# A time-major LSTM recurrence written out in 256 steps, its gated sums on VectorE

## What was changed

The 256 steps are written out on every engine, with no loop. Each h is written into one time-major history of 256 steps (`states`) in place of the ring, and `states` is also the matmul operand of the next step; its lower 64 partitions are also the source of the zero writes to the row buffer. The difference of the two logit weights is formed ahead, so one matmul gives the logit difference. VectorE does the compare and multiply, the scan, and two multiply-adds that build the mixed history (prefix minus suffix shares plus h, by batch row and then time), each in a step of its own; ScalarE carries the last sum of a group. The steps with k % 8 = 0 get three warmers in place of two. GpSimd does nothing in the recurrence. `lstm_output` multiplies the mixed history by a matrix (`mixer`): twice the identity over 16 rows that hold each batch row's total times `bw_att`, chosen by a one-hot block under the history; that block is written by ScalarE in the first attention. In the diff, from `group_steps` on, only lines that are new or stay are shown; they stand in place of the bodies of `lstm` and `lstm_output` above.

```diff
-STEPS = 32
...
-        self.hist = late[0:C, 0:T]
+        self.states = late[:, 0:T]
+        self.mixed = late[0:C + s.B, T:2 * T]
...
-        self.ring = sb("ring", [P, RING, B])
+        self.h0 = sb("h0", [P, B])
+        self.mixer = sb("mixer", [C + B, C])
+        self.diag = sb("diag", [C, C])
...
-    for l in range(2):
-        link(nc.vector.tensor_scalar(m.wlinb[:, l, :], m.ones[0:C, 0:C], m.wlin[:, l:l + 1], None, ALU.mult))
+    link(nc.vector.tensor_tensor(m.wline[:], m.wlin[:, 1:2], m.wlin[:, 0:1], ALU.subtract))
+    link(nc.vector.tensor_scalar(m.wlinb[:], m.ones[0:C, 0:C], m.wline[:, 0:1], None, ALU.mult))
+    link(nc.vector.tensor_tensor(m.blin[:, 2:3], m.blin[:, 0:1], m.blin[:, 1:2], ALU.subtract))
+    link(nc.vector.tensor_scalar(m.mixer[0:C, :], m.ident[0:C, 0:C], 2.0, None, ALU.mult))
+    link(nc.vector.tensor_scalar(m.diag[:], m.ident[0:C, 0:C], m.fwbw[:, 1:2], None, ALU.mult))
...
+            if layer == 0:
+                one_hot = m.ident[C:C + s.B, C:C + s.B].unsqueeze(2).to_broadcast([s.B, s.B, s.L])
+                nc.scalar.copy(m.mixed[C:C + s.B, :].rearrange("c (b t) -> c b t", b=s.B), one_hot)
...
+    def group_steps(g):
+        return slice(g * AHEAD * B, (g + 1) * AHEAD * B)
+    def logit_sums(g):
+        return m.bank[6 + g % 2][0:C, 0:AHEAD * B]
+    def by_row(t):
+        return t.rearrange("c (t b) -> c b t", b=B)
     with nc.Block() as block:
+        def project(k):
             for q in range(4):
+                nc.tensor.matmul(gate_bank(q, k)[0:C, 0:AHEAD * B], m.wi[:, q * C:(q + 1) * C],
+                                 m.xseq[:, k * B:(k + AHEAD) * B], start=True, stop=False, skip_group_check=True)
+        def logits(g):
+            nc.tensor.matmul(logit_sums(g), m.wlinb[:], m.states[0:C, group_steps(g)], start=True, stop=True,
+                             skip_group_check=True).then_inc(lined, 1)
         @block.tensor
         def _(pe):
+            project(0)
+            for k in range(L):
+                if k > 0:
+                    pe.wait_ge(hidden, k)
+                h = m.states[:, (k - 1) * B:k * B] if k > 0 else m.h0[:]
+                for q in range(4):
+                    nc.tensor.matmul(gate_sums(q, k), m.wh[:, q * C:(q + 1) * C], h,
+                                     start=False, stop=True, skip_group_check=True).then_inc(summed, 1)
+                if k % AHEAD == 0 and k > 0:
+                    logits(k // AHEAD - 1)
+                if k % AHEAD == AHEAD - 1:
+                    if k + 1 < L:
+                        project(k + 1)
+                else:
+                    for w in range(WARMERS - 1 if k % AHEAD == 0 else WARMERS):
+                        nc.tensor.matmul(gate_bank(w % 3, k + AHEAD)[0:C, :], m.ones_b[:, 0:C], m.mask[:, 0:512],
+                                         start=True, stop=True, skip_group_check=True)
+            pe.wait_ge(hidden, L)
+            logits(groups - 1)
         @block.scalar
         def _(act):
+            def carry(g):
+                act.wait_ge(scanned, g + 1)
+                nc.scalar.copy(m.add[:, :, 0:1], m.sums[:, :, AHEAD:AHEAD + 1]).then_inc(carried, 1)
+            for k in range(L):
+                act.wait_ge(summed, 4 * k + 1)
+                nc.scalar.activation(m.forget[:], gate_sums(0, k), ACT.Sigmoid).then_inc(forgot, 1)
+                act.wait_ge(summed, 4 * k + 2)
+                nc.scalar.activation(m.factors[:, :, 1], gate_sums(1, k), ACT.Sigmoid).then_inc(entered, 1)
+                act.wait_ge(summed, 4 * k + 3)
+                nc.scalar.activation(m.terms[:, :, 0], gate_sums(2, k), ACT.Tanh).then_inc(entered, 1)
+                act.wait_ge(summed, 4 * k + 4)
+                nc.scalar.activation(m.emit[:], gate_sums(3, k), ACT.Sigmoid)
+                act.wait_ge(celled, k + 1)
+                nc.scalar.activation(m.tanc[:], m.cells[:, :, 1], ACT.Tanh).then_inc(tanned, 1)
+                if k % AHEAD == 3 and k > AHEAD:
+                    carry(k // AHEAD - 1)
         @block.vector
         def _(dve):
+            def weigh(g):
+                dve.wait_ge(lined, g + 1)
+                nc.vector.scalar_tensor_tensor(out=m.add[:, :, 1:], in0=by_row(logit_sums(g)), scalar=m.blin[:, 2:3],
+                                               in1=by_row(m.states[0:C, group_steps(g)]), op0=ALU.is_gt,
+                                               op1=ALU.mult).then_inc(weighted, 1)
+            def scan(g):
+                dve.wait_ge(weighted, g + 1)
+                if g > 0:
+                    dve.wait_ge(carried, g)
                 flat = lambda t: t[:].rearrange("c b t -> c (b t)")
                 nc.vector.tensor_tensor_scan(flat(m.sums), flat(m.keep), flat(m.add), 0.0, ALU.mult, ALU.add).then_inc(scanned, 1)
+            def add_prefix(g):
+                dve.wait_ge(scanned, g + 1)
+                nc.vector.scalar_tensor_tensor(out=mixed3[:, :, g * AHEAD:(g + 1) * AHEAD], in0=m.sums[:, :, 0:AHEAD],
+                                               scalar=m.fwbw[:, 2:3], in1=by_row(m.states[0:C, group_steps(g)]),
+                                               op0=ALU.mult, op1=ALU.add).then_inc(added, 1)
+            def add_suffix(g):
+                dve.wait_ge(added, g + 1)
+                now = mixed3[:, :, g * AHEAD:(g + 1) * AHEAD]
+                nc.vector.scalar_tensor_tensor(out=now, in0=m.sums[:, :, 1:], scalar=m.fwbw[:, 3:4], in1=now,
+                                               op0=ALU.mult, op1=ALU.add).then_inc(mixed, 1)
+            beside = {1: weigh, 2: scan, 3: add_prefix, 4: add_suffix}
+            for k in range(L):
+                dve.wait_ge(forgot, k + 1)
+                nc.vector.tensor_tensor(m.terms[:, :, 1], m.forget[:], m.cells[:, :, 1], ALU.mult).then_inc(entered, 1)
+                dve.wait_ge(entered, 3 * k + 3)
+                nc.vector.tensor_tensor_scan(m.cells[:].rearrange("c b t -> c (b t)"), m.factors[:].rearrange("c b t -> c (b t)"),
+                                             m.terms[:].rearrange("c b t -> c (b t)"), 0.0, ALU.mult, ALU.add).then_inc(celled, 1)
+                dve.wait_ge(tanned, k + 1)
+                nc.vector.tensor_tensor(m.states[0:C, k * B:(k + 1) * B], m.emit[:], m.tanc[:], ALU.mult).then_inc(hidden, 1)
+                if k >= AHEAD and k % AHEAD in beside:
+                    beside[k % AHEAD](k // AHEAD - 1)
+            for step in (weigh, scan, add_prefix, add_suffix):
+                step(groups - 1)
+            dve.wait_ge(mixed, groups)
         @block.sync
         def _(sp):
+            count = (s.ROWS - s.RULE_ZEROS) * C // C // 4
+            quarters = m.rows_in.ap()[s.RULE_ZEROS:s.ROWS, :].rearrange("(q p r) c -> q p (r c)", p=C, q=4)
+            for q in range(4):
+                sp.dma_start(quarters[q], m.states[C:P, 0:count]).then_inc(emptied, 16)
+            sp.wait_ge(emptied, 4 * 16)
 def lstm_output(nc, m, s):
+    C, B, NT = s.C, s.B, s.NT
+    totalled, shared, mixed = m.sem("lout_totalled"), m.sem("lout_shared"), m.sem("lout_mixed")
     norm = Norm(m, s, m.h, "ln_attn1")
     groups = NT // GROUP
+    totals = m.bank[7][0:B, 0:C]
     with nc.Block() as block:
         @block.tensor
         def _(pe):
+            nc.tensor.matmul(totals, m.sums[:, :, AHEAD], m.diag[:], start=True, stop=True).then_inc(totalled, 1)
+            pe.wait_ge(shared, 1)
+            for g in range(groups):
+                for j in range(GROUP):
+                    t = g * GROUP + j
+                    ins = nc.tensor.matmul(m.bank[g][:, j * C:(j + 1) * C], m.mixed[:, t * P:(t + 1) * P], m.mixer[:], start=True, stop=True)
+                ins.then_inc(mixed, 1)
         @block.vector
         def _(dve):
             link = Link(dve, m)
             having = lambda g: 0 <= g < groups
+            dve.wait_ge(totalled, 1)
+            nc.vector.tensor_copy(m.mixer[C:C + B, :], totals).then_inc(shared, 1)
+            for n in range(groups + 2):
+                if having(n):
+                    dve.wait_ge(mixed, n + 1)
+                    hg = m.h[:, tiles_of(n), :]
+                    link(nc.vector.tensor_tensor(hg, hg, m.bank[n][:].rearrange("p (j c) -> p j c", j=GROUP), ALU.add))
+                    norm.open(nc, link, n)
+                if having(n - 1):
+                    norm.close(nc, dve, n - 1)
+                if having(n - 2):
+                    norm.finish(nc, dve, link, n - 2, scale=False)
         @block.scalar
         def _(act):
```

More of the change, by code:

```diff
@@ L26 @@
 TURN = 4
-STEPS = 32
 AHEAD = 8
-RING = 2 * AHEAD
 GROUP = 8
@@ L226, in __init__ @@
         self.wlin = sb("wlin", [C, 2])
-        self.wlinb = sb("wlinb", [C, 2, C])
-        self.blin = sb("blin", [C, 2])
+        self.wline = sb("wline", [C, 1])
+        self.wlinb = sb("wlinb", [C, C])
+        self.blin = sb("blin", [C, 3])
         self.fwbw = sb("fwbw", [C, 4])
         self.xseq = sb("xseq", [C + 1, T + AHEAD * B])
-        self.ring = sb("ring", [P, RING, B])
```

(101 more changed lines are left out.)

7 lines of the change are left out of this document (removed).

## What the kernel has to compute

```python
def step(carry, xp):
    h, c = carry
    gates = xp + h @ W_hh.T
    i, f, g, o = jnp.split(gates, 4, axis=-1)
    c = jax.nn.sigmoid(f) * c + jax.nn.sigmoid(i) * jnp.tanh(g)
    h = jax.nn.sigmoid(o) * jnp.tanh(c)
    return ((h, c), h)
...
lstm_out = _lstm(x, W_ih, W_hh, b_ih, b_hh)                  # 16 x 256 x 64
logits = jnp.einsum('bth,lh->btl', lstm_out, W_lin) + b_lin  # two logits
g = argmax(logits, axis=-1)[..., None]                       # 0 or 1
w = g * lstm_out
inc = jnp.cumsum(w, axis=1)
prefix = inc - w
suffix = inc[:, -1:, :] - inc
return 2.0 * lstm_out + prefix * fw_att + suffix * bw_att
```

## Baseline

| quantity | value |
|---|---|
| time, median of 3 runs | 1122.63 us (1121.4 to 1123.15) |
| the profiled execution: span, first to last instruction | 1109.9 us |
| its mean granted TensorE clock | 0.818 |
| PE busy | 783.5 us, 71% |
| DVE busy | 542.5 us, 49% |
| ACT busy | 368.8 us, 33% |
| POOL busy | 370.4 us, 33% |
| first and last write of h in the recurrence | 344.31 us, 765.10 us |
| end of the output stage's last VectorE operation | 794.79 us |

### Its profile

How to read it: one execution, slowest core, us unless ns; L and a number is a source line. 1 busy time by engine, 2 the same in 40 slices (tenths; PEclk the granted TensorE clock), 3 DMA queues, 4 the chain that set the end, 5 groups by cost and what they waited for, 6 DMA issues and landing times. The chain is left out here.

```text
span 1109.9 us, 20788 instructions
## 1 busy us (share of the span) xinstructions
PE 783.5 (71%) x5681; PEld 547.0 (49%) x5686; DVE 542.5 (49%) x1859; ACT 368.8 (33%) x1753; POOL 370.4 (33%) x510
## 2 busy tenths in 40 slices
PE   0141057269908999999999999996496868899910
PEld 0110035158705555565565655554275715799910
DVE  6151012265685444444444444345667865488831
ACT  0000023135425555554545454543254201233300
POOL 6773710453061111121111111112012027754656
PEclk9995578676857999999988899898599555799965
DMA  1294034204003000000000000000310000466712
GB/s 20 71 125 21 26 82 104 50 17 86 0 1 133 2 0 0 0 0 0 0 0 0 0 0 0 0 0 1 53 24 1 1 6 26 107 142 138 155 39 51
DMA packets 105205, 41.12 MB, mean 37 GB/s; under 512 B 94454, under 2 KB 100825, under 8 KB 104921
## 3 DMA queue, kind: packets, MB, share of 16 engines
q1 hardware_dynamic: 59450, 21.11, 8.3%
q0 software_dynamic: 8192, 7.37, 5.3%
q10 hardware_dynamic: 37536, 12.33, 4.4%
HBM read 20.60 MB, written 20.19 MB: 37 GB/s over the span
## 5 line engine op out<-in xcount | busy, mean ns | idle before, releaser
L1132 PE MATMUL bank<-mask,ones_b 128*64 128x512 bf16 x832 | 233.5, 403 | 0.0
L1121 PEld LDWEIGHTS bank<-ring,wh 128*64 128x64 f32 x2048 | 149.1, 144 | 120.8 <-DVE ring L1191 113.1
L1121 PE MATMUL bank<-ring,wh 128*64 128x16 f32 x2048 | 169.6, 215 | 13.8 <-DVE ring L1191 13.7
L1185 DVE TENSOR_TENSOR terms<-forget,cells 64x16 f32<-64x16 f32 x256 | 55.0, 215 | 150.6 <-ACT forget L1148 150.6
L594 ACT COPY xT<-bank 64x256 f32<-64x256 f32 x148 | 54.4, 368 | 157.3 <-PE bank L585 92.5
L1132 PEld LDWEIGHTS bank<-mask,ones_b 128*64 128x64 bf16 x832 | 78.1, 116 | 51.5 <-issue 14.8
L1148 ACT ACTIVATE forget<-bank 64x16 f32<-64x16 f32 x256 | 45.5, 178 | 149.1 <-PE bank L1121 149.0
L1453 POOL DMA_INDIRECT rows_in<-xc,pos_i x64 | 62.7, 980 | 68.1 <-POOLq L1408 48.9
L1191 DVE TENSOR_TENSOR ring<-emit,tanc 64x16 f32<-64x16 f32 x256 | 43.0, 168 | 72.3 <-ACT tanc L1157 72.3
L1236 POOL TENSOR_TENSOR add<-gT 64x128 f32<-64x128 f32 x32 | 14.4, 449 | 190.1 <-DVE gT L1175 190.1
L1157 ACT ACTIVATE tanc<-cells 64x16 f32<-64x16 f32 x256 | 55.4, 216 | 57.7 <-DVE cells L1188 56.3
(11 more groups left out here) (230 smaller groups left out, 1458.7 us busy)
## 6 DMA issues: line engine op xcount, KB each, us to landing
xb<-rows_in SPq DMA_DIRECT2D x76, 128.0 KB, 2.2
rows_out<-yb ACTq DMA_DIRECT2D x48, 128.0 KB
rows_in<-place SPq DMA_DIRECT2D x2, 1792.0 KB, 8.5
rows_in<-place ACTq DMA_DIRECT2D x4, 768.0 KB, 11.0
rows_out<-hT ACTq DMA_DIRECT2D x22, 128.0 KB, 2.7
late<-in_L_ffn_W SPq DMA_DIRECT2D x1, 2048.0 KB
late<-in_L_tok_rule_transform SPq DMA_DIRECT2D x1, 1600.0 KB, 32.2
rows_in<-xc,pos_i POOLq DMA_INDIRECT x64, 2.1
```

Of the source, the lines that this page charges most:

```text
L1121: nc.tensor.matmul(gate_sums(q, k), m.wh[:, q * C:(q + 1) * C], m.ring[:, (k - 1) % RING, :], start=False, stop=True, skip_group_check=Tru ...
L1132: nc.tensor.matmul(gate_bank(w % 3, k + AHEAD)[0:C, :], m.ones_b[:, 0:C], m.mask[:, 0:512], start=True, stop=True, skip_group_check=True)
L1185: nc.vector.tensor_tensor(m.terms[:, :, 1], m.forget[:], m.cells[:, :, 1], ALU.mult).then_inc(entered, 1)
```

## Timing with the edit

New time over old: 0.9528, so faster.

| | before | after |
|---|---|---|
| time, median (lowest to highest) of 5 runs each | 1122.63 us (1121.14 to 1127.67) | 1070.26 us (1061.03 to 1074.95) |
| ratio after / before | | 0.9528, 95% interval 0.9476 to 0.958 |
| profiled execution: own time, span, mean clock | span 1109.9 us, 0.818 | 1061.03 us, span 1059.3 us, 0.839 |
| first write of h | 344.31 us | 338.56 us |
| first to last write of h (255 steps) | 420.8 us | 382.0 us |

A forecast was written before the change was run, and what follows sets the result against it. One dependent chain (gate matmuls, activations, VectorE scan, tanh, product making h) was taken to bind the recurrence. Savings of 18 + 6 + 2 + 9 - 1 + 3 = 37 us led to a forecast of 1087 us, range 1072 to 1106.

The forecast's parts named there:

- GpSimd's work beside the chain: In the recurrence: GpSimd lengthens three steps in most groups of eight, about 0.55 us a group; removing it saves 18 us.
- The joints between turns of the loop: In the recurrence: seven loop ends, where ScalarE reloads its tables and the step takes about 2.4 us; removal saves 6 us.
- VectorE's new sums: In the recurrence: four sums of about 0.45 us a group should fit the 0.76 us between h's write and first multiply.
- the judgement on the instruction stream: Written-out steps: too slow a fetch of the stream was named as one of the strongest ways to a slower kernel.
- The clock: In the recurrence: some 17 steps of 2.5 us fall at low granted clock; seamless steps may save a few, 3 us.
- Tail and output stage: After the recurrence: last group's tail loses GpSimd hops, 2 us; output stage drops 11 us of VectorE less 2, 9 us.
- The one-hot copy on ScalarE: In the first attention: the added copy on ScalarE costs about 1 us.

## Looking back

### Why the prediction was right on the chain's own terms and missed the clock's

The forecast was 1087 us, from six terms that made 37 us; the kernel took 1070.26 us, 52 us less than before. The main cause is that GpSimd's work left the recurrence: with that work alone taken out of the kernel before, the time fell from 1125.9 to 1092.2 us, 34 us of the 52 (30 us by the ratio of the runs). Steps come in groups of eight, a group start is a step with k % 8 = 0, and a warmer is a matmul whose result nothing reads. Term by term, by the two profiled executions:

- GpSimd's work beside the chain, forecast 18 us: right. Before, the steps at k % 8 = 0, 4 and 7 took 1.62, 1.68 and 1.73 us against 1.49 in quiet ones, 17.8 us in all; after, 1.9 us are left, which makes 15.9. Taking only GpSimd's group work out of the kernel before brought the same 17.8 to 1.9 us.
- The joints between turns of the loop, forecast 6 us: right at 5.3 us. But writing the steps out alone made the kernel slower, 1137.6 us against 1121.35: the 5.3 us went, yet GpSimd then met the write of h (0.44 in place of 0.17 us), and low-clock steps cost 34 us in place of 17.6. The term holds only together with GpSimd's removal.
- VectorE's new sums, forecast to fit the gap behind the write of h: right. Operations of 0.41 to 0.44 us lie there in four steps of eight, and the steps stay at 1.49 us. So was the judgement on the instruction stream: no step waits for it.
- The clock, forecast to give back "a few of them, 3 us": this is the step that failed. In the profiled execution of before, 26 steps were long beyond their place in the group, 24 of them at the low clock, and cost 17.6 us; after, none was, and the granted clock of the recurrence went from 0.94 to 1.00. The prediction had the low-clock steps in view (some 17 of 2.5 us; the writes of h show 11 of 2.5 us and three of 2.2 or 2.3, joints aside) but left their cause open and let most of them stay. They came from things that the change removed. A chain that GpSimd stretches, together with a group start in which TensorE has two warmers, loses the clock. In the changed kernel GpSimd's work put back left 1.0 us of low-clock steps and two warmers 2.3 us, all in the first four steps, yet both together 12.8 us, and the kernel took 1095.4 us against 1074.0 and 1075.4. In the kernel before, three warmers alone brought the 17.6 us to 4 and saved 13 us (1107.9), and GpSimd's removal alone brought them to 9.5. The joints have a share: 9.6 of the 17.6 us stood just behind four of the seven, and 3.8 us still did with GpSimd's work gone.
- Tail and output stage, forecast 2 + 9 us: the tail was right (5.1 to 2.9 us, from the last write of h to TensorE's first matmul of the output stage, or VectorE's first operation there before), the output stage over-sized, 5.3 us in place of 9. The dropped VectorE work is there, but 64 matmuls now feed it (13.91 us, 217 ns each), and VectorE waits 6.2 us for them; the forecast allowed 2 us for that, totals and mixer together.
- The one-hot copy on ScalarE, forecast at 1 us of cost: nothing. It took 3.60 us, and ScalarE then sat idle 10.9 us before its next operation, so nothing waited for it.
- Not forecast: the recurrence began 5.75 us earlier. In the eight kernels profiled here its first write of h lies between 338.6 and 352.1 us, with nearly the same code ahead of it, so this is put down to scatter between executions, and its source is open. The rest behind the output stage was 1.4 us longer.

15.9 + 5.3 + 17.6 + 7.4 + 5.75 - 1.4 makes the 50.6 us by which the spans differ, with 2.2 and 5.3 us of tail and output stage in the 7.4. The errors partly cancel: beside the clock the forecast had 34 us, and 28.6 us came, so it was 5 us too large there; the clock was 15 us too small; and 4 us of scatter in this pair of executions came on top.

GpSimd's leaving thus gave 15.9 us directly, as VectorE's chain operations are no longer stretched (396 and 441 ns at worst before, 170 and 219 ns after), and a part of the 17.6 us of clock: 8 us in the profiled execution of the kernel without it. The other 9.5 us went with the joints and the third warmer. As that warmer alone had already taken 13.6 of the 17.6 us, the gains overlap and can't be divided. These splits are those of one profiled execution each, the one of before was 11 us under its median, and the clock's part scatters: runs of before spread from 1115 to 1127 us at mean clocks of 0.813 to 0.799.

The Trainium skill, page "SBUF — State Buffer", section "SBUF: two separate sides", says that VectorE and GpSimd share a port pair as an exclusive lock, taken also by a VectorE operation with two inputs in that memory while GpSimd reads it, and that the other engine then fully blocks. It says too that whichever starts first gets it for its whole length. The traces agree in the main. The three chain operations that got longer all have two such inputs. In the kernel before with its steps written out, a write of h that met a GpSimd addition ended 0.03 us after it (536.75 against 536.72 us). And in the changed kernel with GpSimd's work back, all 91 of VectorE's multiplies that started just ahead of a GpSimd operation kept their 0.17 us. They don't show a full block beside GpSimd's multiply by a scalar: in the kernel before, all 28 scans that met it ended some 0.16 us before its listed end, and in that changed kernel all 31 writes of h that began within its listed span kept their 0.17 us. GpSimd's spans are rough, so its last part may not be an access.

### What to carry to other kernels

When VectorE is on a latency chain, look at the maximum and the mean, not the median, of its short operations (here 396 against 169 ns), and at what GpSimd does beside the long ones; its work is not free because it is off the chain. When the clock falls in a kernel that looks saturated, look at what stretched the chain just before, and count the lost clock among the costs of that stretch. Filler matmuls queued ahead of a dependent one cost little at the full clock here (the third one of a group start lengthened one step in eight from 1.49 to 1.55 us in the changed kernel, to 1.63 us in the one before) and about 1 us a step at the low one (2.51 us), so a step that is nearly filled has a cliff. Take the profiled execution's own time, not the median, when its terms are summed against a total.

### What the runs showed of the hardware that was not expected

- Two nearly harmless weakenings cost more together than their sum. In the changed kernel, GpSimd's stretch alone left the granted clock of the recurrence at 1.00 and two warmers alone at 0.99; together it was 0.96, though with GpSimd's work released at other places. In the kernel before with its steps written out, where the write of h was stretched too, it was 0.90. Past the first steps the fall came within about two steps of a group start, where TensorE had had two or three warmers in place of four. The Trainium skill, page "TensorE: Matmul & The Clock Gate", section "What's actually happening", says that the clock has two levels, 1.2 and 2.4 GHz, and follows how busy TensorE has been recently. The traces agree: 0.50 is granted in such stretches, four warmers take 1.89 us there against 1.03.
- The cost of GpSimd's neighbourhood depends on who starts first. Six operations a group cost 17.8 us in the kernel before. Six of the same shapes lengthened the changed kernel's recurrence by 8.2 us with one release, and their stretch was 5.7 us with another: at k % 8 = 7 they began with or up to 0.13 us behind VectorE's operations, where before they began 0.01 and 0.08 us ahead.
- 256 steps written out, some 12 matmul records and as many weight loads in each, ran without a visible stall for instructions: no step is over 1.55 us, with 63 packets on the instruction queues against 27.
